# The routed half of the first feed-forward on gathered rows, between two loops over groups

## The diff under test

F0K keeps the router and the shared expert only. For each group the layer-normed rows are scattered to DRAM, each token twice, into the regions of its two experts (W); the place of a row is its rank among the group's rows of that expert, by a matmul with a triangle of ones, plus a running count (F0Y). The loop over groups is cut in two, the first attention in one and the second in the other. Between them a table of blocks is built (RT), and a loop of 72 blocks of 256 rows (X) loads a block's rows and its expert's three weight matrices at addresses read into registers from the table, runs the expert and stores the result. In the second loop each group gathers its two results per token and adds them, scaled, to the stored sum (G). With eight regions padded to whole blocks the count is 64 + 8. PSUM goes from 4 A and 3 D banks to 3 and 4, and R1 moves between two halves of the second attention's projections (QA, QB). The core of the diff, stage order first, then SyncE, GpSimd, ScalarE, VectorE, TensorE:

```diff
+XB = 256
+REGION = B * S + XB
+XN = B * S * 2 // XB + E
+N_DUMP = 11
+X_TRIP, X_RING = 12, 4
+X_TRIPS = XN // X_TRIP
+NT = XN + 5
+DUMP = 100
+ROWS = E * REGION + (DUMP + 2 - B * S * 2 // XB) * XB
...
-FIRST = [("N", 0), ("L0A", 0), ("KT", 0), ("Q", 0), ("N", 1), ("L0B", 0), ("L0A", 1), ("F0K", 0), ("Q", 1)]
-LOOP = [("N", 2), ("L0B", 1), ("L1", 0), ("L0A", 2), ("R1", 0), ("F0K", 1), ("Q", 2), ("F1", 0)]
-LAST = [("L0B", 1), ("L1", 0), ("R1", 0), ("F0", 1), ("F1", 0), ("L1", 1), ("R1", 1), ("F1", 1)]
-TRIPS = G - 2
+SECTIONS = [
+    (1, [("N", 0), ("L0A", 0), ("KT", 0), ("Q", 0)]),
+    (G - 1, [("N", 1), ("L0B", 0), ("L0A", 1), ("F0K", 0), ("Q", 1), ("F0Y", 0), ("W", 0)]),
+    (1, [("L0B", G - 1), ("F0", G - 1), ("F0Y", G - 1), ("W", G - 1), ("RT", 0), ("XF", 0)]),
+    (X_TRIPS, [("X", 0)]),
+    (1, [("XL", 0), ("G", 0), ("QA", 0), ("QB", 0)]),
+    (G - 1, [("G", 1), ("L1", 0), ("QA", 1), ("R1", 0), ("QB", 1), ("F1", 0)]),
+    (1, [("L1", G - 1), ("R1", G - 1), ("F1", G - 1)]),
+]
+OPEN, ATTN0, ROUTED, EXPERTS, TURN, ATTN1, CLOSE = range(len(SECTIONS))
...
+            def s_w(g, at):
+                sp.wait_ge(d_done, at("d_done"))
+                sp.dma_start(x2_kept[g], x2[:]).then_inc(kept, 16)
+                sp.wait_ge(place, at("place"))
+                sp.dma_start(sc_kept[g], sc[:]).then_inc(kept, 16)
+                sp.wait_ge(sent, at("sent", 16 * 2 * NB))
...
+            def s_rt(g, at):
+                sp.wait_ge(table_ready, at("table", 17))
+                sp.wait_ge(sent, at("sent"))
+                for e in range(E):
+                    end = sp.value_load(ends[0:1, e:e + 1], min_val=0, max_val=ROWS - XB)
+                    sp.dma_start(xs[bass.ds(end, XB), :].rearrange("(r p) d -> p r d", r=2), zero_rows).then_inc(padded, 16)
+                sp.wait_ge(padded, 16 * (E + N_DUMP))
...
+            def load_rows(entry, k):
+                row = sp.value_load(table[0:1, 0, entry], min_val=0, max_val=ROWS - XB)
+                sp.dma_start(xs_in[:, k % X_RING, :, :], xs[bass.ds(row, XB), :].rearrange("(r p) d -> p r d", r=2)
+                             ).then_inc(xs_loaded[k % X_RING], 16)
+            def load_expert(entry, k):
+                e = sp.value_load(table[0:1, 1, entry], min_val=0, max_val=E)
+                for part, src in enumerate((w0g, w0u, w0d.rearrange("p u h d -> p u (h d)"))):
+                    sp.dma_start(ws[:, k % X_RING, part, :], src[:, bass.ds(e, 1), :].rearrange("p u n -> p (u n)")
+                                 ).then_inc(ws_loaded[k % X_RING], 16)
+            def store_rows(entry, k, done):
+                sp.dma_start(ys_b[entry].rearrange("r p d -> p r d"), ys_sb[:, k % X_RING, :, :]).then_inc(done, 16)
+            ys_b = ys.rearrange("(n r p) d -> n r p d", r=2, p=128)
...
+            def s_x(g, at):
+                for j in range(X_TRIP):
+                    k = at.t * X_TRIP + j
+                    sp.wait_ge(a_full, at("a_full", 2 * j - 2))
+                    load_rows(bass.ds(k + 5, 1), j + 3)
+                    sp.wait_ge(d_done, at("d_done", 2 * j))
+                    load_expert(bass.ds(k + 4, 1), j + 2)
+                    store_rows(k, j - 2, ys_stored[(j - 2) % X_RING])
...
+            def p_w(g, at):
+                pool.wait_ge(place, at("place"))
+                pool.tensor_tensor(passed[:, 0:1], zeros[:, 0:1], zeros[:, 0:1], ALU.add)
+                for k in range(2):
+                    for b in range(NB):
+                        pool.indirect_dma_start(xs, bass.IndirectOffsetOnAxis(pos[:, k * NB + b:k * NB + b + 1], 0),
+                                                xn["F0"][:, b, :], None).then_inc(sent, 16)
+            def gather(at):
+                pool.wait_ge(comb, at("comb"))
+                pool.wait_ge(back_ready, at("back", 4))
+                pool.tensor_tensor(passed[:, 1:2], zeros[:, 0:1], zeros[:, 0:1], ALU.add)
+                for k in range(2):
+                    for b in range(NB):
+                        pool.indirect_dma_start(yg[:, k, b, :], None, ys,
+                                                bass.IndirectOffsetOnAxis(pos_y[:, k * NB + b:k * NB + b + 1], 0)).then_inc(y_loaded, 16)
+            def combine(at):
+                pool.wait_ge(y_loaded, at("y_in", 16 * 2 * NB))
+                pool.wait_ge(g_loaded, at("g_in", 48))
+                if at.section == ATTN1:
+                    pool.wait_ge(xn2_ready, at("xn2"))
+                for k in range(2):
+                    pool.tensor_tensor(yg[:, k, :, :], yg[:, k, :, :], scg[:, k, :].unsqueeze(2).broadcast_to([128, NB, D]),
+                                       ALU.mult).then_inc(comb, 1)
+                pool.wait_ge(comb, at("comb", 1))
+                pool.tensor_tensor(xc[:], xg[:], yg[:, 0, :, :], ALU.add).then_inc(comb, 1)
+                pool.wait_ge(comb, at("comb", 3))
+                pool.tensor_tensor(xc[:], xc[:], yg[:, 1, :, :], ALU.add).then_inc(comb, 1)
...
                     blk = er[:, n % RING, 0:HB * SC].rearrange("p (h k) -> p h k", h=HB)
                     pool.wait_ge(rsum, at("rsum", n + 1))
                     pool.tensor_tensor(blk, blk, rrc[:, n % RING, :].unsqueeze(2).broadcast_to([128, HB, SC]),
                                        ALU.mult).then_inc(pnorm, 1)
+                    if n == 1 and at.section == ATTN1:
+                        gather(at.before())
+                    if n == 6 and at.section == ATTN1:
+                        combine(at.before())
+                    if n == 13 and at.section == ATTN1:
+                        p_ln(at.before(), 7)
                 p_ln(at, 6)
...
+            def a_x(g, at):
+                for j in range(X_TRIP):
+                    act.wait_ge(d_done, at("d_done", 2 * (j - 2) + 1))
+                    nc.scalar.activation(sg[:, j % 2, :], bank(at, 2 * j), ACT.Silu).then_inc(a_done, 1)
+                    nc.scalar.activation(xsT[:, (j + 1) % 2, :], bank(at, 2 * j + 1)[:, 0:XB], ACT.Copy).then_inc(a_done, 1)
...
+            def v_x(g, at):
+                for j in range(X_TRIP):
+                    dve.wait_ge(a_done, at("a_done", 2 * j + 1))
+                    nc.vector.tensor_tensor(hid_x[:, j % 4, :, :], bank(at, 2 * j).rearrange("p (h t) -> p h t", h=2),
+                                            sg[:, j % 2, :].rearrange("p (h t) -> p h t", h=2), ALU.mult).then_inc(d_done, 1)
+                    k = (j - 1) % X_RING
+                    dve.wait_ge(ys_stored[k], at("ys_out", 16 + 16 * ((j - 1) // X_RING + (k >= 2))))
+                    nc.vector.tensor_copy(ys_sb[:, k, :, :], bank(at, 2 * j + 1)[:, 0:2 * D].rearrange("p (r d) -> p r d", r=2)).then_inc(d_done, 1)
...
+            def v_f0y(g, at):
+                router0(at)
+                dve.wait_ge(kept, at("kept", 16))
+                nc.vector.tensor_tensor(x2[:], bank(at, 0).rearrange("p (b d) -> p b d", b=NB), x1[:], ALU.add).then_inc(d_done, 1)
...
                 router(PM, xTf, w0r_sb).then_inc(m_full, 1)
-                for u in range(U0 + 1):
-                    if u < U0:
-                        w = U0 - 1 if u == 0 else u - 1
+                for half in range(2):
+                    cols = slice(half * 128, half * 128 + 128)
+                    pe.matmul(a_bank(at, g0_job(at, half)), w0g_sb[:, cols], xTf, start=True, stop=True).then_inc(a_full, 1)
+                    pe.matmul(d_bank(at, half), w0u_sb[:, cols], xTf, start=True, stop=True).then_inc(d_full, 1)
+                if with_kt:
+                    for j in range(KT_EARLY, 2 * NB):
...
+            def t_f0y(g, at):
+                pe.wait_ge(d_done, at("d_done"))
+                dst = d_bank(at, 0)
+                for b in range(NB):
+                    for half in range(2):
+                        last = pe.matmul(dst[:, b * D:(b + 1) * D], hid[:, 0, half, b * S:(b + 1) * S],
+                                         w0d_sb[:, half, :], start=(half == 0), stop=(half == 1))
+                last.then_inc(d_full, 1)
...
+            def turn_rows(at, job, k):
+                dst = a_bank(at, job)
+                for r in range(2):
+                    last = pe.transpose(dst[:, r * 128:(r + 1) * 128], xs_in[:, k % X_RING, r, :], ident[:])
+                last.then_inc(a_full, 1)
+            def expert_out(at, job, k):
+                dst = d_bank(at, job, job - (2 if at.stage() == "X" else 1))
+                for r in range(2):
+                    for half in range(2):
+                        last = pe.matmul(dst[:, r * D:(r + 1) * D], hid_x[:, k % 4, half, r * 128:(r + 1) * 128],
+                                         ws[:, k % X_RING, 2, half * D:(half + 1) * D], start=(half == 0), stop=(half == 1))
+                last.then_inc(d_full, 1)
...
+            def t_x(g, at):
+                for j in range(X_TRIP):
+                    pe.wait_ge(ws_loaded[j % X_RING], at("ws_in", 48 * (j // X_RING + 1)))
```

(207 more changed lines are left out.)

524 lines of the change are left out of this document (343 added, 181 removed).

## The computation

```python
x = x + tanh(g_xattn[0]) * L0_xattn(layernorm(x), ctx, ctx)        # cosine attention, 16 heads
x = x + tanh(g_ffn[0])   * L0_ffn(layernorm(x))
x = x + tanh(g_xattn[1]) * L1_xattn(layernorm(x), ctx, ctx, mask)  # softmax attention, 16 heads
x = x + tanh(g_ffn[1])   * L1_ffn(layernorm(x))

def L0_ffn(x):                                                     # 8 routed experts, 128 -> 256 -> 128, float32
    expert = lambda x, Wg, Wu, Wd: silu(x @ Wg.T) * (x @ Wu.T) @ Wd.T
    scores, idx = top_k(sigmoid(x @ Wr.T + rb), 2)
    cw = (one_hot(idx, 8) * scores[..., None]).sum(-2)
    out = expert(x, Wg_s, Wu_s, Wd_s)
    for e in range(8):
        out = out + cw[..., e:e+1] * expert(x, Wg[e], Wu[e], Wd[e])
    return out
```

## Baseline

| | before |
|---|---|
| median of three executions | 3061.14 us (3060.02 to 3063.55) |
| profiled execution: its time, its span | 3057.67 us, 3055.9 us |
| granted TensorE clock, mean over the span | 0.942 |
| TensorE (matmul) busy | 2726.2 us, 89% |
| VectorE busy | 2047.2 us, 67% |
| ScalarE busy | 1654.4 us, 54% |
| GpSimd busy | 681.0 us, 22% |
| moved by DMA | 130.08 MB, mean 43 GB/s |

### Its profile

How to read it: one execution, slowest core, us unless ns; L and a number is a source line. 1 busy time by engine, 2 the same in 40 slices (tenths; PEclk the granted TensorE clock), 3 DMA queues, 4 the chain that set the end, 5 groups by cost and what they waited for, 6 DMA issues and landing times.

```text
span 3055.9 us, 60713 instructions
## 1 busy us (share of the span) xinstructions
PE 2726.2 (89%) x19264; PEld 2072.2 (68%) x19264; DVE 2047.2 (67%) x5093; ACT 1654.4 (54%) x4617; POOL 681.0 (22%) x740
## 2 busy tenths in 40 slices
PE   4888999988998999989989999899989999899897
PEld 3676676766757667676766767667676676767666
DVE  3656676666667676676766766676676766766566
ACT  4447374473645646365473744737456473754534
POOL 3213121131221312212131221312213131221202
PEclk8989999999999899999999999999999999999898
DMA  4230110302003030030301203020030301203000
GB/s 139 63 88 8 43 51 7 92 8 70 24 8 92 8 83 11 11 89 8 92 1 37 63 7 92 8 72 22 7 92 8 89 5 29 71 8 84 8 4 4
DMA packets 238441, 130.08 MB, mean 43 GB/s; under 512 B 11568, under 2 KB 236656, under 8 KB 237680
## 3 DMA queue, kind: packets, MB, share of 16 engines
q1 hardware_dynamic: 238064, 125.47, 15.2%
HBM read 120.19 MB, written 5.24 MB: 41 GB/s over the span
## 4 chain that ended last, share of the span: by engine, by line
issue 62%; POOL 15%; PE 12%; DVE 6%; ACT 2%; SPq 1%; POOLq 1%; DMA 1%; DVEq 0%; ACTq 0%
POOL er L562 7%; POOL v_sb L535 3%; POOL rst L499 2%; PE PA L1325 2%; PE PD L1334 2%; PE PD L1326 2%; DVE nw L790 1%; PE PM L1181 1%; DVE v_sb L795 1%; DVE xn_L L751 1%; PE PM L1086 1%; POOL pT_hid L527 1%; PE PD L1172 1%; PE PD L1304 1%; POOL rst L497 1%
## 5 line engine op out<-in xcount | busy, mean ns | idle before, releaser
L658 ACT ACTIVATE er<-er,nmx 128x120 f32<-128x120 f32 x1024 | 391.2, 389 | 15.3 <-DVE nmx L880 14.6
L683 ACT ACTIVATE oT<-PA 128x512 f32<-128x512 f32 x288 | 170.4, 597 | 394.1 <-PE PA L1325 387.2
L637 ACT ACTIVATE er<-er,zk 120x128 f32<-120x128 f32 x1024 | 309.0, 388 | 128.5 <-DMA er<-scratch 97.1
L562 POOL TENSOR_TENSOR er<-er,rrc 128x480 f32<-128x480 f32 x256 | 252.1, 987 | 470.5 <-DVE rrc L897 470.0
L1325 PE MATMUL PA<-er,w0g_sb 128*128 128x512 f32 x576 | 311.4, 623 | 2.2 <-ACT oT L683 2.2
L981 DVE TENSOR_TENSOR pT_hid<-PD,oT 128x512 f32<-128x512 f32 x288 | 194.3, 688 | 177.2 <-PE PD L1326 140.3
L1326 PE MATMUL PD<-er,w0u_sb 128*128 128x512 f32 x576 | 305.2, 612 | 0.0
L1334 PE MATMUL PD<-w0d_sb,pT_hid 128*128 128x128 f32 x2304 | 280.3, 276 | 11.1 <-DVE x L996 11.1
L1334 PEld LDWEIGHTS PD<-w0d_sb,pT_hid 128*128 128x128 f32 x2304 | 269.0, 192 | 25.5 <-DVE x L996 15.0
L535 POOL TENSOR_TENSOR v_sb<-v_sb,rkh 120x1024 f32<-120x1024 f32 x64 | 122.8, 1920 | 695.6 <-PE PA L1139 686.4
L1172 PE MATMUL PD<-pT_hid,v_sb 120*64 120x128 f32 x3584 | 260.6, 293 | 5.0 <-ACT pT_hid L663 5.0
(11 more groups left out here) (226 smaller groups left out, 6363.7 us busy)
## 6 DMA issues: line engine op xcount, KB each, us to landing
er<-scratch SPq DMA_DIRECT2D x256, 240.0 KB, 4.8
ab<-scratch SPq DMA_DIRECT2D x256, 128.0 KB, 3.5
x_in<-x SPq DMA_DIRECT2D x16, 256.0 KB, 3.7
out<-x SPq DMA_DIRECT2D x16, 256.0 KB, 3.4
c_in<-ctx_in SPq DMA_DIRECT2D x16, 240.0 KB, 4.5
c_raw<-ctx_in SPq DMA_DIRECT2D x16, 240.0 KB, 3.2
mask_in<-mask SPq DMA_DIRECT2D x16, 240.0 KB, 3.3
w0g_sb<-w0g SPq DMA_DIRECT2D x1, 1152.0 KB, 5.9
```

Source lines behind the costliest of these rows:

```text
L562: pool.tensor_tensor(blk, blk, rrc[:, n % RING, :].unsqueeze(2).broadcast_to([128, HB, SC]), ALU.mult).then_inc(pnorm, 1)
L637: last = nc.scalar.activation(row, row, ACT.Tanh, bias=zk[:, head:head + 1])
L658: last = nc.scalar.activation(row, row, ACT.Exp, bias=nmx[:, n % RING, i:i + 1], scale=DH ** -0.5, accum_out=rsm[:, n % RING, i:i + 1])
L683: nc.scalar.activation(sg[:, j % 2, :], bank(at, g0_job(with_kt, j // 2, j % 2)), ACT.Silu).then_inc(a_done, 1)
```

## A guess before measuring

TensorE was taken to set the pace where the change acts, and SyncE to limit the new block loop. The terms: 3061 - 670 + 65 + 290 + 70 + 40 = 2856, so 2850 us, range 2750 to 2960 us.

## On the chip

Run time went up by 8.1%.

| | before | after |
|---|---|---|
| median | 3060.58 us (3052.99 to 3063.55) | 3306.4 us (3303.85 to 3311.04) |
| ratio, 95% interval | | 1.0809 [1.0785, 1.0833] |
| span of the profiled execution | 3055.9 us | 3309.3 us |
| granted TensorE clock, mean | 0.942 | 0.858 |

Both medians are of four executions. The kernel became 8% slower. From the page after: busy time and share of the span by engine, the granted clock and the DMA engines' busy share in 40 slices, and one group (busy, mean ns of one | idle time before it and its releaser), which answers to the earlier trace rows.

What follows compares the result with a forecast made beforehand.

Steps and rivals of the forecast that it cites:

- The saving per group: Loops over groups, TensorE: dropping eight experts takes away 45 us, key transposes of about 3 stay; 42 us, 670 for 16 groups.
- GpSimd's gathers and scatters at 40 us: Second loop: eight gathers and four additions queue between GpSimd's normalisations, 1.8 us idle apiece; with the scatters 40 us added.
- Lost cover at 4 us a group: Loops over groups: query norms' DRAM round trip and scaling of the values lose cover; 4 us more idle a group, 65 us.
- Blocks at 4.0 us, 290 us: New block loop: SyncE's five DMA issues (3.4 us) and two register reads limit a block at 4.0 us; 72 blocks, 290 us.
- Draining between the loops at 70 us: Between the loops: last group's routing, table, first loads, then first gather, sum and norm run in series; 70 us added.
- The strongest way to a slower kernel: Block loop held by SyncE's register reads and dynamically addressed loads, 7 us or more a block: 3070 us or more; slower 0.10.
- the full clock of the experts' stretch: Before the change, TensorE runs the nine experts from 1422.89 to 1475.36 us with hardly a gap, at full granted clock.

## Afterwards

### Why the prediction was wrong

The forecast was 2850 us, 210 less than before; the time was 3306.4. The main cause is that the transfers by index stood in in-order queues ahead of the attention's work, in every group. SyncE waited for the scatters to land before it issued the next group's reads, and GpSimd issued the gathers in the middle of the softmax. With SyncE's wait moved to GpSimd the kernel took 3151.1 us; with the gathers left out for plain reads of fixed rows 3190.6; with both 3031.7, less than the 3059.0 of the kernel before. Together they are 275 of the 456 us that the forecast missed.

Term by term:

- **The saving per group: the step that failed.** The forecast took 42 us for eight experts, gave back 4 us for lost cover and 2.5 for GpSimd's transfers, and kept about 35. The two loops save 4.2 us a group (181.4 against 185.6). The experts did go: the feed-forward's own stretch shrank by 33 us, from 59.3 us before (head norms to the query norms' transpose, which starts at 1475.36 us) to 26.7 after (transposes to the next attention's first scores, with 5.1 us of waiting for the ranking in it):

```profile
1416.11 0.59 PE L1086 MATMUL PM<-oT,head_of 128*32 128x512 f32 x1 [1.95 <-POOL pT_hid L527]
```

```profile
861.00 0.60 PE L1442 MATMUL PA<-ident,xn_F 128*128 128x128 f32 x4
...
887.72 0.57 PE L1557 MATMUL PD<-qT,kT 64*120 64x128 f32 x1
```

  Of these 33 us, 28 came back. Three of TensorE's waits grew by 434 us together, 27 us a group: in the first attention for VectorE, which waits for SyncE's read of `ab` from DRAM; in the second for GpSimd's normalisations; in the second feed-forward for VectorE.
- **SyncE's wait for the scatters: not in the sum at all.** The forecast priced the scatters as GpSimd's time alone. The store of the places waits for all eight to land, and SyncE issues in order: 155 us. The line was in the diff; the question not asked was what the same queue has to issue next, and who waits for that.
- **GpSimd's gathers and scatters at 40 us: too small.** With the gathers left out the kernel took 116 us less. The forecast set the 1.8 us of mean idle time between two normalisations against the work put in. But eight gathers of 1.25 us come in one piece, five normalisations queue up behind them, and TensorE stands for 8 us.
- **Lost cover at 4 us a group: too small, and for another reason.** The forecast thought of the query norms' round trip and the scaling of the values. It did not have the ranking of the experts on VectorE: left out on top of the two edits above it gave 105 us (3031.7 to 2927.1), left out of the kernel before 16 us (3060.1 to 3043.9). So some 89 us of it, 5 to 6 us a group, were exposed by the change. What the forecast's own two items cost was not tried.
- **Blocks at 4.0 us, 290 us: right, with SyncE as the limit.** 72 blocks took 305 us, 4.2 us each; SyncE's rounds come 4.13 us apart, and its record shows no wait in them. The parts were off and cancelled: the forecast put 0.69 us on each of five issues and left 0.6 us for two register reads; from one issue to the next it took 0.45 to 0.58 us, and 1.31 to 1.32 where a register read stood between. The 2.9 us of matmuls a block, which the sum did not use, are 3.3 by the plain ratio of 1792 to 3072 columns; about 3.1 was measured.
- **Draining between the loops at 70 us: too large.** Before, 14 trips of 185.6 us leave 457 us of the span, 86 more than the two groups in them need (371). After, 15 trips of 82.2 and of 99.2 us leave 588 us; less one group (181) and the blocks (305) that is 102. The kernel before had ends of nearly the same length.

So 4.2 us a group less (67 us), 305 us for the blocks, and ends longer by 16 take the profiled span of 3056 us to 3310, against 3309 measured. Set against the forecast, the loops fell short by 498 us, the blocks cost 15 more, and the ends 54 less.

The strongest way to a slower kernel was named as a slow block loop, 7 us a block. The kernel was slower, and the block loop was not why.

Open: with SyncE's wait moved and both the gathers and the ranking left out the kernel takes 2927 us, 77 over the forecast. The trace of that run shows TensorE waiting 91 us for the first attention's products and 53 us for its scores on VectorE, and the granted clock at 0.907 where the kernel before has 0.942. How much of the 77 us each is was not tried.

The forecast named the full clock of the experts' stretch and left out that it could change. After the change the mean granted clock is 0.858, and the trace shows it fall with the waits. In one trip it is 0.50 (1.2 GHz) from 884.2 to 888 us, after the 5.1 us wait for the ranking, then 0.52 to 891 and 1.00 to 894; it is 0.50 again from 900 us, in the wait for `ab`, to 909.9, over the first matmuls behind it. The same eight matmuls of the output projection, right behind that wait and 5 us later:

```profile
907.89 2.07 PE L1547 MATMUL PM<-wout_sb,oT 128*128 128x128 f32 x8 [14.55 <-DVE oT L1116]
...
912.68 1.16 PE L1547 MATMUL PM<-wout_sb,oT 128*128 128x128 f32 x8
```

So a wait also slows the work that follows it; no run changed the clock alone, and its share of the loss is not shown.

### What to carry to other kernels

When work that filled one engine goes away, list per trip what stood in its shadow on every other engine, and price that as exposed. When a transfer by index is added, look up what the issuing queue and the queue that waits for its end have to do next: a wait in an in-order queue costs what stands behind it, not its own length. Mean idle time between pieces of work is no room for ten microseconds in one piece.

### What the runs showed of the hardware

An indirect transfer of 128 rows of 512 bytes holds GpSimd's queue for 0.94 to 1.06 us (252 of 256; the other four take up to 1.57), with 0.30 us to the next: eight take 10 us. SyncE's read of an address from SBUF into a register, which no row had priced before, takes 0.27 us.

VectorE's ranking in the first loop runs into GpSimd. The same comparison, 128x256 from SBUF, by line: shortest, median and longest time in ns, first and last start, after the change.

```profile
L1220 DVE TENSOR_TENSOR cmp_a<-prob x16: 426/2068/2070, 137.1 to 1356.8; 128x256 f32<-128x256 f32 x16
...
L1220 DVE TENSOR_TENSOR cmp_a<-choice x16: 412/415/425, 1825.2 to 3291.5; 128x256 f32<-128x256 f32 x16
```

In the first loop it takes five times as long, in fifteen groups of sixteen; in the last group, where GpSimd is idle beside it, it takes 0.43 us. In the fifteen GpSimd is scaling the values, from 792.34 to 800 us in one trip and from 874.56 in the next, four multiplications of 1.9 us each:

```profile
874.56 7.66 POOL L717 TENSOR_TENSOR v_sb<-v_sb,rkh 120x1024 f32<-120x1024 f32 x4 [10.14 <-DVE zk L1082]
```

```profile
876.74 0.29 DVE L1294 COPY qrowT<-PD 128x128 f32<-128x128 f32 x1
876.95 1.41 DVE L1239 TENSOR_SCALAR prob<-gth 128x32 f32<-128x32 f32 x1
878.39 2.07 DVE L1220 TENSOR_TENSOR cmp_a<-prob 128x256 f32<-128x256 f32 x1
880.38 2.12 DVE L1221 TENSOR_TENSOR cmp_b<-prob 128x256 f32<-128x256 f32 x1
882.53 0.42 DVE L1223 TENSOR_TENSOR cmp_b<-cmp_b,before 128x256 f32<-128x256 f32 x1
```

Three operations that read SBUF alone end near where one of GpSimd's multiplications ends (878.4, 880.3, 882.2), and once these are over the next takes 0.42 us; the copy out of PSUM ahead of them is not held. That makes 4.6 us of the 5.1 us that TensorE waits for `sel`, the ranking's result (1.41, 2.07 and 2.12 us where 0.17 and twice 0.42 us would do). In the kernel before only `prob` was caught in this ranking, and its comparisons took 0.42 us; there the second feed-forward's comparison fell beside the same multiplications and took 2.03 us. No run moved the multiplications, so that they hold VectorE is read from these coincidences. The Trainium skill, "SBUF — State Buffer", section "SBUF: two separate sides", says that VectorE and GpSimd share one pair of SBUF ports as an exclusive lock, held for a whole instruction, and that a VectorE operation takes part in it in a two-port mode, or with two SBUF inputs against a GpSimd operation that reads SBUF; the trace agrees, with the figures above.
